# Attention: two of 32 score rows go through ScalarE and GpSimd on their way to the maximum

## The chip, the cores and the metric

The kernel runs on one core of a Trainium2 chip. The core has TensorE (PE, matmuls; PEld is its weight load), VectorE (DVE), ScalarE (ACT), GpSimd (POOL) and SyncE (SP, here a queue of DMAs). The metric is the time of one execution on the device in microseconds; lower is better. The profile shows one execution with the start and the end of each instruction.

## The reference

The model is a chain of four blocks on `x` of shape 4 x 1024 x 128: attention with 16 heads of 8 columns and a Gaussian bias on the scores, a layer of 64 small experts, a linear attention, and a layer of 8 experts. The change is in the first block:

```python
scores = jnp.einsum('bhqd,bhkd->bhqk', q, k) / jnp.sqrt(jnp.float32(D))
scores = scores + G                      # G = -(j - P)**2 * 2 / Z**2, P and Z per head and query
probs = jax.nn.softmax(scores, axis=-1)
ctx = jnp.einsum('bhqk,bhkd->bhqd', probs, v)
```

The softmax needs the maximum of each query's 1024 scores before the exponential.

## The kernel before

Attention works on batch `b` (4) and group `u` of four heads (4 a batch); a group has two halves of 512 queries, so there are 32 half-groups. Each is worked through twice. **Once for the maxima:** the scores of 128 queries (one head) against 512 keys are one matmul into a PSUM bank, a *score row* here; a half-group has 4 heads x 4 query tiles x 2 key halves = 32 of them. VectorE reduces a row to 128 maxima in `mx` (L802), merges the two key halves into `mrow` (L781), TensorE turns it (L664), ScalarE copies the result into `mT` (L743), and a DMA writes it into a spare row of the query operand (L592), so that the second pass subtracts the maxima in its matmul. **Once for the context:** scores with keys on the partitions (L676), two heads to a 1024-wide piece; the exponential on ScalarE (L758); the product with the values (L695). Every half-group TensorE turns the context (L650), and VectorE divides by the sums (L789, L796).

The two passes are interleaved: while one half-group is in its second pass, the next one's rows are in their first. A half-group's second pass has eight steps of two score pairs; I call eight steps, counted from the wait for the maxima's DMA, a *beat*, and number its steps 0 to 7. A step's order on TensorE is: score pair, score rows *a* and *b*, values, score pair, rows *c* and *d*, values. Row 0b is row b of step 0. A half-group's rows stand in steps 5 to 7 of one beat and 0 to 4 of the next. The turn of the context stands in step 2 behind b, and all of step 2's first values behind it; the turn of the maxima stands in step 6 between a and b.

The order is written out by hand in a list of events (`Ring`): each event has a place in steps (`lo + k + 0.1, 0.2, 0.6, 0.7` for a, b, c, d), a kind (`X` a row, `M` the turn of the maxima, `C` that of the context), and the events take three PSUM banks in turn. So an event's matmul waits until the third event before it has left its bank: `tp_free` from VectorE for `X` and `C`, `m_copied` from ScalarE for `M` (L640 to L647). All engines run through the same list in order.

VectorE in one beat: 32 rows, one merge behind row 4d, the division behind 2b. ScalarE: 16 exponentials, one copy of the context (128x512) and one of the turned maxima. GpSimd has nothing in the stage but the sum of values and bias for a later group, once every two beats (L413).

Of the kernel before, what the change touches and what calls it, by code (L numbers as in the profile page):

```python
# [434 lines left out]
class Ring:  # L435
# [6 lines left out]
    def __init__(self, events, after=None, b=None):  # L442
        self.events, self.after = sorted(events, key=lambda x: x[0]), after
        if after is None:
            self.at = self.filled = self.by_dve = 0
        elif b is None:
            self.at, self.filled = after.at + len(after.events), after.filled + after.count("MXC")
            self.by_dve = after.by_dve + after.count("XC")
        else:

            assert len(self.events) % self.BANKS == 0
            self.at = after.at + len(after.events)
            self.filled = (b - 1) * self.count("MXC") + (after.filled + after.count("MXC"))
            self.by_dve = (b - 1) * self.count("XC") + (after.by_dve + after.count("XC"))

    def count(self, kinds, n=None):
# [3 lines left out]
        return (self.at + n) % self.BANKS  # L460

    def full(self, n):
        return self.filled + self.count("MXC", n + 1)

    def emptied(self, n):
        return self.by_dve + self.count("XC", n + 1)
# [8 lines left out]
def attend(nc, t, sem, ps):  # L475

    ctx = ExitStack()
    with ctx:  # L478
        def sb(name, shape, dt=F32):
            return ctx.enter_context(nc.sbuf_tensor(name, shape, dt))  # L480
# [10 lines left out]
        qT, kT, loaded = t["aqT"], t["akT"], t["loaded"]  # L491
        probs = sb("probs", [P, SLOTS, 2, QH])
        mx = sb("mx", [P, GH, TB, 2])
        mrow = sb("mrow", [P, GH, HT], F32R)
        mT = [sb(f"mT{i}", [GH * HT, P], F32R) for i in range(2)]
        ctxT = [sb(f"ctxT{i}", [P, QH]) for i in range(2)]
# [4 lines left out]
        f32 = lambda ap: ap.bitcast(F32)  # L501

        (s_ready, p_ready, pv_done, half_copied, tp_full, tp_free, m_copied, m_in, dve_own, dve_c,
         zeroed) = (sem("p2_" + n) for n in (
             "scores_ready", "probs_ready", "pv_done", "half_copied", "tp_full", "tp_free",
             "maxima_copied", "maxima_in", "dve_steps", "den_ready", "rows_zeroed"))
        block = ctx.enter_context(nc.Block())

        def maxima(w, steps):
            lo = HS * (w - 1) - LEAD
            out = []
            for j in range(GH * HT * 2):
                k, r = divmod(j, 4)
                if k in steps:
                    out.append((lo + k + (0.1, 0.2, 0.6, 0.7)[r], "X", w,
                                ((2, 3, 0, 1)[r], w % 2 * HT + k // 2, k % 2)))
            return out


# [1 line left out]
        def maxima_turned(w):  # L523
            return [(HS * w - LEAD + 1.2, "M", w, None)]
# [4 lines left out]
        ALL, EARLY, LATE = range(HS), range(LEAD), range(LEAD, HS)  # L529
        LAST_ROWS = maxima(0, ALL)[-1][3]  # L530

        FIRST = maxima(0, ALL) + maxima_turned(0) + maxima(1, EARLY)

        def batch_events(first, last):
            out = [] if first else context_turned(-1)
# [25 lines left out]

        for r in (first_ring, batch0, ring_of(1, False, False)):
            assert all(x[1] == "X" for x in r.events[-Ring.BANKS:])

        def batches(eng, body):

# [51 lines left out]
        @block.gpsimd  # L618
        def _(pool):
            for b in range(2, B):  # L620
                split_operands(pool, t, b)
            with pool.Fori(1, B) as b:
                for u in range(NG):

                    pool.wait_ge(pv_done, (b * NG + u - NG + 1) * STEPS)
                    build_values(pool, t, bass.ds(b * TB, TB), u)

        @block.tensor
        def _(e):
            def event(b, ring, n):  # L630

                _, kind, u, at = ring.events[n]
                if kind == "-":
                    return
                bank = tp[ring.bank(n)]
                m = ring.before(n)
                if m < 0:
                    if ring.after is not None:

                        e.wait_ge(tp_free, ring.by_dve + (m + 1))  # L640
                else:
                    _, was, w, half = ring.events[m]
                    if was == "M":
                        e.wait_ge(m_copied, b * HALVES + w + 1)
                    else:
                        e.wait_ge(tp_free, ring.emptied(m))
                if kind == "C":  # L647
                    e.wait_ge(half_copied, b * 2 * NG + u + 1)
                    for i in range(4):
                        last = e.transpose(bank[:, i * P:(i + 1) * P], ctxT[u % 2][:, i * P:(i + 1) * P],  # L650
                                           t["ident"][:])
                elif kind == "X":
# [13 lines left out]
                last.then_inc(tp_full, 1)  # L666
# [66 lines left out]
        @block.scalar  # L733
        def _(a):
            def maxima_rows(b, ring, n):

                u = ring.events[n][2]
                bank = tp[ring.bank(n)]
                a.wait_ge(tp_full, ring.full(n))
                if ring.after is not None and (ring is not batch0 or u >= 2):  # L740

                    a.wait_ge(m_in, (b * HALVES + u - 1) * 16)
                a.activation(mT[u % 2][:], bank[0:GH * HT, 0:P], ACT.Copy).then_inc(m_copied, 1)  # L743

            def context(b, u):

                a.wait_ge(pv_done, b * BS + 8 * (u + 1))
                a.activation(ctxT[u % 2][:], ctxp[:], ACT.Copy).then_inc(half_copied, 1)

            def body(b, first, last):  # L750
                ring = ring_of(b, first, last)
                rows = [n for n, x in enumerate(ring.events) if x[1] == "M"]
                for n in range(2 * BS):
                    k = n // 2
                    a.wait_ge(s_ready, b * 2 * BS + n + 1)
                    if n % 2 == 0 and (k >= 4 or not first):
                        a.wait_ge(pv_done, b * BS + k - 3)
                    a.activation(probs[:, n % SLOTS, :, :], scores[:, n % 2, :, :], ACT.Exp)\  # L758
                        .then_inc(p_ready, 1)
                    while rows and ring.events[rows[0]][0] < k + (1 if n % 2 else 0.5):  # L760
                        maxima_rows(b, ring, rows.pop(0))
                    if n % 2 == 0 and k % 8 == 1 and (k > 1 or not first):
                        context(b, k // 8 - 1)
                if last:
                    context(b, 2 * NG - 1)

            for n, x in enumerate(first_ring.events):
                if x[1] == "M":
                    maxima_rows(0, first_ring, n)
            batches(a, body)  # L770

        @block.vector
        def _(dve):
            def row_maxima(b, w, ring, n):

                dve.wait_ge(tp_free, ring.emptied(n))
                if ring.after is not None:

                    dve.wait_ge(m_copied, b * HALVES + w)
                half = mx[:, :, w % 2 * HT:(w % 2 + 1) * HT, :]  # L780
                dve.tensor_tensor(mrow[:], half[:, :, :, 0], half[:, :, :, 1], ALU.max).then_inc(dve_own, 1)  # L781

            def event(b, ring, n):
# [15 lines left out]
                elif kind == "X":  # L799
                    dve.wait_ge(tp_full, ring.full(n))  # L800
                    h, i, c = at
                    dve.reduce_max(mx[:, h, i, c:c + 1], bank[:], X_AXIS).then_inc(tp_free, 1)  # L802
                    if at[0] == LAST_ROWS[0] and at[1] % HT == LAST_ROWS[1] and at[2] == LAST_ROWS[2]:
                        row_maxima(b, u, ring, n)

            def body(b, first, last):
                ring = ring_of(b, first, last)
                for n in range(len(ring.events)):
                    event(b, ring, n)

            for n in range(len(first_ring.events)):
                event(0, first_ring, n)
            batches(dve, body)
CH = 4
NC = NT // CH
# [1991 lines left out]
```

## Time and profile before

| | us |
|---|---|
| median of 3 runs (lowest, highest) | 1424.55 (1422.68, 1428.94) |
| the profiled execution, its span | 1423.5, 1421.7 |
| span from 200 to 600: PE, DVE, ACT, POOL busy, of 400 | 394.1, 380.1, 318.3, 6.6 |
| reductions of score rows (L802): count, mean | 1024, 0.680 |
| exponentials (L758): count, mean | 512, 1.026 |
| first and last merge of maxima (L781) | 77.1, 738.9 |

Busy time says how long an engine had an instruction in it. Matmuls are pipelined, so busy PE is not PE at its peak. In the timeline rows below, a line is a run of like instructions with its count; an idle time in brackets stands ahead of the first of them and names what ended it. Matmuls of one step overlap, and so do successive reductions by a little.

### The profile page before, as it was taken

Reading aid. Unit: us, or ns where it says so; the run is one execution under the profiler, and the core shown is the slowest. Engines: PE = TensorE matmul, PEld = TensorE weight load, DVE = VectorE, ACT = ScalarE, POOL = GpSimd, SP = SyncE. Lnnn points to the kernel's source line nnn. Section 1 sums busy time; section 2 is a strip of 40 time slices with the busy share of each in tenths; the row PEclk is TensorE's granted clock in tenths of the full one; section 3 lists DMA queues with packets and bytes.
Section 4 is the critical chain, followed back from the end, with each engine's and each line's share of the span. In section 5 each row is a group of like instructions: output and inputs, shape, how many; then the busy total and the mean of one; then the engine's idle time right before and its main releaser. Section 6 shows DMA issues by size and latency. Waiting matters only on the chain. (4 is left out here: it accounts for less than half of the span.)

```text
span 1421.7 us, 26802 instructions
## 1 busy us (share of the span) xinstructions
PE 1231.5 (87%) x9363; PEld 704.4 (50%) x9363; DVE 1069.3 (75%) x2785; ACT 787.3 (55%) x1106; POOL 353.5 (25%) x343
## 2 busy tenths in 40 slices
PE   7999999999999999999997881277699599889993
PEld 4533444444444444444434551166256377778873
DVE  5588999999999999999972988533267555567565
ACT  5337878877878878777885550011155343244441
POOL 5410000000000000000001431675223325767552
PEclk9759999999999999999997995555799799899997
DMA  5714512212212211210110115383720001222244
GB/s 197 262 62 157 174 58 87 87 58 87 88 37 81 88 73 72 102 42 32 58 58 1 45 60 180 59 182 93 266 89 1 1 2 35 58 69 86 66 128 131
DMA packets 75021, 124.75 MB, mean 88 GB/s; under 512 B 11684, under 2 KB 46354, under 8 KB 74827
## 3 DMA queue, kind: packets, MB, share of 16 engines
q1 hardware_dynamic: 67787, 110.02, 22.7%
q0 software_dynamic: 7104, 13.02, 4.0%
q8 instruction: 78, 1.28, 0.4%
q14 instruction: 52, 0.43, 0.1%
HBM read 61.16 MB, written 66.29 MB: 90 GB/s over the span
## 5 line engine op out<-in xcount | busy, mean ns | idle before, releaser
L802 DVE TENSOR_REDUCE mx<-psum 128x1 f32<-128x512 f32 x1024 | 624.1, 680 | 37.9 <-PE psum L659 37.9
L758 ACT ACTIVATE probs<-psum 128x1024 f32<-128x1024 f32 x512 | 519.9, 1026 | 144.2 <-PE psum L676 144.2
L659 PE MATMUL psum<-akT,aqT 32*128 32x512 f32 x1024 | 387.5, 517 | 9.2 <-DVE mx L802 2.4
L695 PE MATMUL psum<-probs,vaug 128*32 128x256 f32 x4096 | 327.6, 398 | 0.1
L676 PE MATMUL psum<-aqT,akT 32*128 32x512 f32 x1024 | 260.7, 501 | 0.1
L659 PEld LDWEIGHTS psum<-akT,aqT 32*128 32x128 f32 x1024 | 179.0, 189 | 63.4 <-DVE mx L802 49.6
L676 PEld LDWEIGHTS psum<-aqT,akT 32*128 32x128 f32 x1024 | 97.2, 185 | 203.2 <-issue 184.7
L695 PEld LDWEIGHTS psum<-probs,vaug 128*32 128x32 f32 x4096 | 85.1, 109 | 124.3 <-ACT probs L758 59.8
L413 POOL TENSOR_TENSOR vaug<-vrows,bv_sb 128x256 f32<-128x256 f32 x16 | 11.5, 726 | 511.4 <-PE psum L695 511.4
L2089 POOL DMA_INDIRECT pair_rows<-yo,dest x78 | 77.6, 995 | 54.3 <-DVE dest L2588 40.7
L2080 POOL DMA_INDIRECT slot_rows<-slotrows,slot x64 | 62.2, 971 | 30.6 <-issue 15.4
L2596 DVE TENSOR_TENSOR hid<-sil,psum 128x256 f32<-128x256 f32 x78 | 32.7, 419 | 39.9 <-ACT sil L2403 39.9
L1631 PE MATMUL psum<-yk,ident 128*128 128x512 f32 x96 | 45.6, 627 | 18.6 <-DMA yk<-pick_rows 17.7
L2403 ACT ACTIVATE sil<-psum 128x256 f32<-128x256 f32 x78 | 30.0, 384 | 56.8 <-PE psum L2284 56.1
L2308 PE MATMUL psum<-down,hidT 128*128 x312 | 52.3, 290 | 0.0
L932 POOL TENSOR_TENSOR X<-X,bo 128x512 f32<-128x512 f32 x8 | 10.1, 1272 | 163.6 <-POOLq L478 162.8
L1409 PE MATMUL psum<-xgT,w1b 128*88 128x64 f32 x256 | 37.3, 341 | 10.6 <-ACT xgT L1438 5.5
L1438 ACT ACTIVATE xgT<-psum 128x512 f32<-128x512 f32 x8 | 4.8, 597 | 73.2 <-PE psum L1399 73.1
L1409 PEld LDWEIGHTS psum<-xgT,w1b 128*88 128x88 f32 x256 | 35.9, 252 | 13.6 <-ACT xgT L1438 8.1
L2397 ACT ACTIVATE xh<-psum 128x128 fp32r<-128x128 f32 x78 | 21.7, 278 | 35.5 <-PE psum L2263 35.5
L2308 PEld LDWEIGHTS psum<-down,hidT 128*128 128x128 f32 x312 | 40.7, 190 | 0.0
L1631 PEld LDWEIGHTS psum<-yk,ident 128*128 128x128 f32 x96 | 18.8, 202 | 40.8 <-issue 40.7
(304 smaller groups left out, 1820.3 us busy)
## 6 DMA issues: line engine op xcount, KB each, us to landing
slot_rows<-pads SPq DMA_DIRECT2D x32, 585.0 KB
pick_rows<-zeros SPq DMA_DIRECT2D x48, 256.0 KB
yk<-pick_rows SPq DMA_DIRECT2D x8, 1536.0 KB, 6.8
aqT<-query_operands SPq DMA_DIRECT2D x16, 512.0 KB, 3.7
akT<-key_operands SPq DMA_DIRECT2D x16, 512.0 KB, 4.6
xg<-slot_rows SPq DMA_DIRECT2D x78, 65.0 KB
query_operands<-qhi SPq DMA_DIRECT2D x8, 512.0 KB
key_operands<-khi SPq DMA_DIRECT2D x8, 512.0 KB
```

What stands on the lines that cost most here:

```text
L659: last = e.matmul(bank[:], qT[g][r, i * P:(i + 1) * P], kT[g][r, c * 512:(c + 1) * 512], start=True, stop=True)
L676: last = e.matmul(scores[:, n % 2, j, :], kT[g][r, kt * P:(kt + 1) * P], qT[g][r, hf * QH:(hf + 1) * QH], start=True, stop=True)
L695: last = e.matmul(ctxp[h * R:(h + 1) * R, q], vaug[g][:, kt, h, :], probs[:, (2 * k + h // 2) % SLOTS, h % 2, q], start=(kt == 0 and part ...
L758: a.activation(probs[:, n % SLOTS, :, :], scores[:, n % 2, :, :], ACT.Exp)\
L802: dve.reduce_max(mx[:, h, i, c:c + 1], bank[:], X_AXIS).then_inc(tp_free, 1)
L1409: last = e.matmul(ps[2 + 2 * a + g % 2][0:I0, x * CAP:(x + 1) * CAP], up_w[:, g % WB5, a, x * I0:(x + 1) * I0], xT[:, g % 2, x * CAP:(x + ...
L1631: last = e.matmul(ps[0][:], t["ident"][:], yk[c % YB][:, :, s * D:(s + 1) * D], start=(s == 0), stop=(s == K0 - 1))
L2080: pool.indirect_dma_start(out=t["slots"], out_offset=bass.IndirectOffsetOnAxis(ap=slot[:, c * CH + k, a:a + 1], axis=0), in_=rows[:, c % R ...
L2089: pool.indirect_dma_start(out=t["ypair"], out_offset=bass.IndirectOffsetOnAxis(ap=dest[:, n % (2 * YB):n % (2 * YB) + 1], axis=0), in_=yo[ ...
L2308: last = e.matmul(bank, hidT[:, n % 2, i * P:(i + 1) * P], w_down[:, bass.ds(expert[n] * F1 + i * D, D)], start=False, stop=(i == 1))
L2403: a.activation(sil[:, n % 2, :], ps[2 + n % 2][:, 0:F1], ACT.Silu).then_inc(sl, 1)
L2596: dve.tensor_tensor(hid[:, n % 2, :], sil[:, n % 2, :], ps[2 + n % 2][:, F1:2 * F1], ALU.mult)\
```

## The change

Of each half-group's rows, from the second half-group on, the second row of its steps 3 and 5 (0b and 2b of the beat) becomes an event of a new kind, `A`. TensorE multiplies it as before, at the same place in the order. ScalarE then copies the 128x512 bank into `wide` in SBUF. GpSimd halves the copy three times, from 512 to 64 columns, each halving as max(lower - upper, 0) + upper in three instructions that wait for each other. VectorE takes the maximum over what is left of both rows in one reduction, just before the merge. The bank of an `A` row is released by ScalarE's copy. The merge moves from behind the half-group's last row to as late as the ring allows. GpSimd's loop is written out, and builds a later group's values behind every other half-group's rows.

```diff
-            self.filled = (b - 1) * self.count("MXC") + (after.filled + after.count("MXC"))
+            self.filled = (b - 1) * self.count("MXCA") + (after.filled + after.count("MXCA"))
...
+        wide, over, left = sb("wide", [P, 2, 512]), sb("over", [P, 256]), sb("left", [P, 2, 64])
...
+        HEADS, WIDE_R, WIDE_STEPS = (2, 3, 0, 1), 1, (3, 5)
...
+                    wide_row = aside and r == WIDE_R and k in WIDE_STEPS
+                    out.append((lo + k + (0.1, 0.2, 0.6, 0.7)[r], "A" if wide_row else "X", w,
+                                (HEADS[r], w % 2 * HT + k // 2, k % 2)))
...
@@ gpsimd
-            with pool.Fori(1, B) as b:
-                for u in range(NG):
+            for w in range(1, B * HALVES):
+                for z in range(2):
+                    r = 2 * (w - 1) + z
+                    pool.wait_ge(wide_copied, r + 1)
+                    if z == 0 and w > 1:
+                        pool.wait_ge(wide_used, w - 1)
+                    for n in (256, 128, 64):
+                        step = 9 * r + {256: 0, 128: 3, 64: 6}[n]
+                        lower, upper = wide[:, z, 0:n], wide[:, z, n:2 * n]
+                        pool.tensor_tensor(over[:, 0:n], lower, upper, ALU.subtract).then_inc(halvings, 1)
+                        pool.wait_ge(halvings, step + 1)
+                        pool.tensor_scalar(over[:, 0:n], over[:, 0:n], 0.0, None, ALU.max).then_inc(halvings, 1)
+                        pool.wait_ge(halvings, step + 2)
+                        out = left[:, z, :] if n == 64 else lower
+                        pool.tensor_tensor(out, over[:, 0:n], upper, ALU.add).then_inc(halvings, 1)
+                        pool.wait_ge(halvings, step + 3)
+                b, u = divmod(w // 2 + 3, NG)
+                if w % 2 and 0 < b < B:
                     pool.wait_ge(pv_done, (b * NG + u - NG + 1) * STEPS)
-                    build_values(pool, t, bass.ds(b * TB, TB), u)
+                    build_values(pool, t, slice(b * TB, (b + 1) * TB), u)
@@ tensor, the wait for a bank
+                    elif was == "A":
+                        e.wait_ge(wide_copied, wide_count(b, w, half) + 1)
@@ scalar
+            def wide_row(b, ring, n):
+                _, _, w, at = ring.events[n]
+                m = wide_count(b, w, at)
+                a.wait_ge(tp_full, ring.full(n))
+                if m > 1:
+                    a.wait_ge(halvings, 9 * (m - 1))
+                a.activation(wide[:, m % 2, :], tp[ring.bank(n)][:], ACT.Copy).then_inc(wide_copied, 1)
@@ vector, row_maxima
                 dve.wait_ge(tp_free, ring.emptied(n))
                 if ring.after is not None:
+                    dve.wait_ge(halvings, (b * HALVES + w) * 18)
+                    cell = lo + w % 2 * HT * 2
+                    dve.reduce_max(flat[:, cell:cell + gap + 1:gap], left[:], X_AXIS).then_inc(wide_used, 1)
+                    dve.wait_ge(wide_used, b * HALVES + w)
                     dve.wait_ge(m_copied, b * HALVES + w)
...
-                    if at[0] == LAST_ROWS[0] and at[1] % HT == LAST_ROWS[1] and at[2] == LAST_ROWS[2]:
-                        row_maxima(b, u, ring, n)
+            def ring_events(b, ring):
+                turns = {}
+                for m, x in enumerate(ring.events):
+                    if x[1] == "M":
+                        rows = [n for n in range(m) if ring.events[n][1:3] == ("X", x[2])]
+                        turns[max(rows[-1], m - Ring.BANKS - 1)] = x[2]
+                for n in range(len(ring.events)):
+                    event(b, ring, n)
+                    if n in turns:
+                        row_maxima(b, turns[n], ring, n)
```

VectorE, about one beat of the first batch, before: `mx` are the maxima by row, `mrow` the merged ones, `rden` and `att` the division.

```order
L796 TENSOR_TENSOR att<-psum,rden 128x4x32 [waits operands_stored_0,p2_den_ready]
L802 TENSOR_REDUCE mx<-psum 128x1 [waits p2_tp_full] x10
L781 TENSOR_TENSOR mrow<-mx 128x16 [waits p2_maxima_copied,p2_tp_free]
L802 TENSOR_REDUCE mx<-psum 128x1 [waits p2_tp_full] x22
L789 RECIPROCAL rden<-psum 128x16 [waits p2_tp_full]
L796 TENSOR_TENSOR att<-psum,rden 128x4x32 [waits p2_den_ready]
```

The same place of the changed kernel; `left` is what the halvings leave.

```order
L844 TENSOR_TENSOR att<-psum,rden 128x4x32 [waits operands_stored_0,p2_den_ready]
L850 TENSOR_REDUCE mx<-psum 128x1 [waits p2_tp_full] x12
L824 TENSOR_REDUCE mx<-left 128x2 [waits p2_halvings,p2_tp_free]
L829 TENSOR_TENSOR mrow<-mx 128x16 [waits p2_maxima_copied,p2_wide_used]
L850 TENSOR_REDUCE mx<-psum 128x1 [waits p2_tp_full] x18
L837 RECIPROCAL rden<-psum 128x16 [waits p2_tp_full]
L844 TENSOR_TENSOR att<-psum,rden 128x4x32 [waits p2_den_ready]
```

The merge now stands behind two more rows (5a and 5b), with a reduction of `left` ahead of it, and 18 rows follow to the division in place of 22: two fewer because they are before the merge, two because they are gone.

ScalarE over the same beat, before: exponentials (`probs`), the copy of the context (`ctxT`) and of the maxima (`mT`).

```order
L758 ACTIVATE probs<-psum 128x1024 x6
L748 ACTIVATE ctxT<-psum 128x512
L758 ACTIVATE probs<-psum 128x1024 x10
L743 ACTIVATE mT<-psum 16x128
L758 ACTIVATE probs<-psum 128x1024 x6
```

And of the changed kernel, with the copies of 0b and 2b into `wide`.

```order
L774 ACTIVATE mT<-psum 16x128
L798 ACTIVATE probs<-psum 128x1024 x4
L783 ACTIVATE wide<-psum 128x512
L798 ACTIVATE probs<-psum 128x1024 x2
L788 ACTIVATE ctxT<-psum 128x512
L798 ACTIVATE probs<-psum 128x1024 x2
L783 ACTIVATE wide<-psum 128x512
L798 ACTIVATE probs<-psum 128x1024 x8
```

The copy of 0b stands two exponentials ahead of the context's copy, that of 2b two behind it.

## Rows read from the trace of the kernel before

**Rows 1.** Windows: start:end, length, busy us (count) PE, PEld, DVE, ACT, POOL; clock; DMA.

```profile
200.00:600.00 400.00, 394.12 (x3740) 168.62 (x3739) 380.12 (x665) 318.32 (x342) 6.55 (x9) 1.00 0.20 77
```

**Rows 2.** Timeline of VectorE, one beat: start us, length, engine, instruction, count [idle before].

```profile
399.23 0.68 DVE L802 TENSOR_REDUCE mx<-psum 128x1 f32<-128x512 f32 x1
399.94 0.18 DVE L781 TENSOR_TENSOR mrow<-mx 128x16 fp32r<-128x16 f32 x1
400.03 3.75 DVE L802 TENSOR_REDUCE mx<-psum 128x1 f32<-128x512 f32 x6
404.14 9.66 DVE L802 TENSOR_REDUCE mx<-psum 128x1 f32<-128x512 f32 x16 [0.35 <-PE psum L659]
...
414.82 6.07 DVE L802 TENSOR_REDUCE mx<-psum 128x1 f32<-128x512 f32 x10 [0.53 <-PE psum L659]
...
421.01 3.75 DVE L802 TENSOR_REDUCE mx<-psum 128x1 f32<-128x512 f32 x6
425.12 0.69 DVE L802 TENSOR_REDUCE mx<-psum 128x1 f32<-128x512 f32 x1 [0.35 <-PE psum L659]
```

**Rows 3.** Timeline of TensorE's matmuls, places in the same beat.

```profile
402.56 0.50 PE L659 MATMUL psum<-akT,aqT 32*128 32x512 f32 x1
...
403.57 0.49 PE L659 MATMUL psum<-akT,aqT 32*128 32x512 f32 x2
...
408.28 0.69 PE L659 MATMUL psum<-akT,aqT 32*128 32x512 f32 x2
...
409.48 0.69 PE L659 MATMUL psum<-akT,aqT 32*128 32x512 f32 x2
...
412.66 0.66 PE L650 MATMUL psum<-ident,ctxT 128*128 128x128 f32 x4
...
414.25 0.51 PE L659 MATMUL psum<-akT,aqT 32*128 32x512 f32 x2
```

**Rows 4.** Timeline of TensorE's weight loads, the turn of the context.

```profile
412.65 0.42 PEld L650 LDWEIGHTS psum<-ident,ctxT 128*128 128x128 f32 x4 [0.42 <-DVE mx L802]
```

**Rows 5.** Timeline of ScalarE in the same beat.

```profile
407.61 1.03 ACT L758 ACTIVATE probs<-psum 128x1024 f32<-128x1024 f32 x1 [0.17 <-PE psum L676]
...
410.01 1.02 ACT L758 ACTIVATE probs<-psum 128x1024 f32<-128x1024 f32 x1 [0.17 <-PE psum L676]
410.93 0.59 ACT L748 ACTIVATE ctxT<-psum 128x512 f32<-128x512 f32 x1
411.41 1.95 ACT L758 ACTIVATE probs<-psum 128x1024 f32<-128x1024 f32 x2
414.78 1.02 ACT L758 ACTIVATE probs<-psum 128x1024 f32<-128x1024 f32 x1 [1.43 <-PE psum L676]
```

**Rows 6.** Groups by form: smaller reductions of VectorE; busy us, mean ns | idle before.

```profile
L1150 DVE TENSOR_REDUCE gden<-xrow 128x4 f32<-128x256 f32 x8 | 3.3, 414 | 1.0 <-ACT xrow L984 1.0
L2487 DVE TENSOR_REDUCE inchunk<-mask 128x8 f32<-128x32 f32 x8 | 1.7, 210 | 0.8
```

**Rows 7.** Groups by form: instructions of GpSimd.

```profile
L932 POOL TENSOR_TENSOR X<-X,bo 128x512 f32<-128x512 f32 x8 | 10.1, 1272 | 163.6 <-POOLq L478 162.8
...
L2074 POOL TENSOR_TENSOR mean_rstd<-mean_rstd,neg_half 128x4 f32<-128x4 f32 x8 | 8.3, 1043 | 26.2 <-DVE mean_rstd L2457 26.1
```

**Rows 8.** Timeline of GpSimd at the stage's start: a cast, then the subtraction behind it.

```profile
75.11 1.04 POOL L367 CAST qhi<-att 128x1024 fp32r<-128x1024 f32 x1 [11.09 <-DMA query_operands<-colo]
76.29 2.35 POOL L368 TENSOR_TENSOR att<-att,qhi 128x1024 fp32r<-128x1024 f32 x1
```

**Rows 9.** Windows: the stage's start.

```profile
60.00:110.00 50.00, 48.30 (x189) 20.13 (x189) 43.58 (x71) 14.75 (x16) 10.58 (x7) 0.50 0.30 109
```

**Rows 10.** Timeline of VectorE beside that subtraction; mrow: count, ns min/median/max.

```profile
76.37 0.68 DVE L802 TENSOR_REDUCE mx<-psum 128x1 f32<-128x512 f32 x1
...
77.08 1.58 DVE L781 TENSOR_TENSOR mrow<-mx 128x16 fp32r<-128x16 f32 x1
...
L781 DVE TENSOR_TENSOR mrow<-mx x32: 174/175/1583, 77.1 to 738.9; 128x16 fp32r<-128x16 f32 x32
```

More of the change, by code:

```diff
@@ L446, in __init__ @@
         elif b is None:
-            self.at, self.filled = after.at + len(after.events), after.filled + after.count("MXC")
+            self.at, self.filled = after.at + len(after.events), after.filled + after.count("MXCA")
             self.by_dve = after.by_dve + after.count("XC")
@@ L462, in full @@
     def full(self, n):
-        return self.filled + self.count("MXC", n + 1)
+        return self.filled + self.count("MXCA", n + 1)
     def emptied(self, n):
@@ L503, in attend, with maxima @@
         (s_ready, p_ready, pv_done, half_copied, tp_full, tp_free, m_copied, m_in, dve_own, dve_c,
-         zeroed) = (sem("p2_" + n) for n in (
+         zeroed, wide_copied, halvings, wide_used) = (sem("p2_" + n) for n in (
              "scores_ready", "probs_ready", "pv_done", "half_copied", "tp_full", "tp_free",
-             "maxima_copied", "maxima_in", "dve_steps", "den_ready", "rows_zeroed"))
+             "maxima_copied", "maxima_in", "dve_steps", "den_ready", "rows_zeroed",
+             "wide_copied", "halvings", "wide_used"))
         block = ctx.enter_context(nc.Block())
-        def maxima(w, steps):
+        HEADS, WIDE_R, WIDE_STEPS = (2, 3, 0, 1), 1, (3, 5)
+        lo, gap = HEADS[WIDE_R] * TB * 2 + WIDE_STEPS[0], WIDE_STEPS[1] - WIDE_STEPS[0]
+        flat = mx[:].rearrange("p h i c -> p (h i c)")
+        def maxima(w, steps, aside=True):
             lo = HS * (w - 1) - LEAD
@@ L516, in maxima @@
                 if k in steps:
-                    out.append((lo + k + (0.1, 0.2, 0.6, 0.7)[r], "X", w,
-                                ((2, 3, 0, 1)[r], w % 2 * HT + k // 2, k % 2)))
+                    wide_row = aside and r == WIDE_R and k in WIDE_STEPS
+                    out.append((lo + k + (0.1, 0.2, 0.6, 0.7)[r], "A" if wide_row else "X", w,
+                                (HEADS[r], w % 2 * HT + k // 2, k % 2)))
             return out
@@ L530, in attend @@
         LAST_ROWS = maxima(0, ALL)[-1][3]
-        FIRST = maxima(0, ALL) + maxima_turned(0) + maxima(1, EARLY)
+        FIRST = maxima(0, ALL, False) + maxima_turned(0) + maxima(1, EARLY)
         def batch_events(first, last):
@@ L563, in attend, with wide_count @@
             assert all(x[1] == "X" for x in r.events[-Ring.BANKS:])
+        def wide_count(b, w, at):
+            k = 2 * (at[1] % HT) + at[2]
+            return 2 * (b * HALVES + w - 1) + WIDE_STEPS.index(k)
         def batches(eng, body):
@@ L651, in event @@
                                            t["ident"][:])
-                elif kind == "X":
+                elif kind in "XA":
                     h, i, c = at
@@ L751, in body @@
                 ring = ring_of(b, first, last)
-                rows = [n for n, x in enumerate(ring.events) if x[1] == "M"]
+                rows = [n for n, x in enumerate(ring.events) if x[1] in "MA"]
                 for n in range(2 * BS):
@@ L760, in body @@
                     while rows and ring.events[rows[0]][0] < k + (1 if n % 2 else 0.5):
-                        maxima_rows(b, ring, rows.pop(0))
+                        m = rows.pop(0)
+                        if ring.events[m][1] == "A":
+                            wide_row(b, ring, m)
+                        else:
+                            maxima_rows(b, ring, m)
                     if n % 2 == 0 and k % 8 == 1 and (k > 1 or not first):
@@ L802, in event, with body @@
                     dve.reduce_max(mx[:, h, i, c:c + 1], bank[:], X_AXIS).then_inc(tp_free, 1)
-                    if at[0] == LAST_ROWS[0] and at[1] % HT == LAST_ROWS[1] and at[2] == LAST_ROWS[2]:
-                        row_maxima(b, u, ring, n)
-            def body(b, first, last):
-                ring = ring_of(b, first, last)
+            def ring_events(b, ring):
[4 more added lines that the diff above has]
+                        turns[max(rows[-1], m - Ring.BANKS - 1)] = x[2]
                 for n in range(len(ring.events)):
                     event(b, ring, n)
-            for n in range(len(first_ring.events)):
-                event(0, first_ring, n)
+                    if n in turns:
+                        row_maxima(b, turns[n], ring, n)
+            def body(b, first, last):
+                ring_events(b, ring_of(b, first, last))
+            ring_events(0, first_ring)
             batches(dve, body)
```

## The prediction

> **What bounds the kernel now.** I read the engines' busy time over the attention stage first. Between 200 and 600 us VectorE is busy 380.1 of 400 us, TensorE 394.1 (its matmuls are pipelined, so that is no proof of a limit), ScalarE 318.3 and GpSimd 6.6 [rows 1]. By that row a kernel that takes work from VectorE and gives it to GpSimd should gain. So I then read VectorE's own timeline of one beat, to see whether its work is one unbroken queue that sets the pace. A beat is eight steps; the rows of a step are called a and b (after the first score pair) and c and d (after the second), as in the section on the kernel.
>
> The beat from 404.14 to 425.12 lasts 20.98 us and falls into two stretches, each begun by a reduction that waits for TensorE, 0.35 us at row 6c and 0.53 us at row 2c [rows 2]. Inside a stretch the reductions follow each other every 0.599 us ((9.66 - 0.68) / 15), the 0.68 us of one overlapping the next by 0.08.
>
> What ends a stretch is not VectorE's last instruction in it. **First stretch**, 6c to 2c: row 1d is the fourteenth reduction, it starts at 404.14 + 13 x 0.599 = 411.93 and ends at 412.61, and TensorE's turn of the context (L650), which needs that bank, starts at 412.66 [rows 3]; its weight load waits 0.42 us for VectorE [rows 4]. From there TensorE runs alone: the turn, two halves of values, the scores, and row 2c at 414.25, reduced at 414.82. The reductions of 2a and 2b, the reciprocal and the division by it lie beside this. **Second stretch**, 2c to 6c: ten reductions, the merge of the maxima (mrow, L781), then 5a to 5d. Row 5d starts at 421.01 + 3 x 0.599 = 422.81 and ends at 423.49; row 6b needs its bank and starts on TensorE at 402.56 + 20.98 = 423.54, 6c is issued 1.01 later (402.56 to 403.57) and reduced 0.57 after that [rows 2, 3]. Rows 6a and 6b lie beside this.
>
> So 4 of a beat's 32 reductions are already free, and the places of the two removed ones decide: they are 0b and 2b.
>
> **The change part by part.** *Row 2b* leaves VectorE behind 1d, where the turn of the context is what is awaited. It is worth 0: VectorE's 0.53 us of idle before 2c becomes longer.
>
> *Row 0b* lies inside the first stretch, but what follows it cannot come sooner. TensorE issues 0c at 408.28, behind values and scores [rows 3], and nothing there changes, because 0b is still multiplied, at the same place and behind the same bank. A reduction starts 0.57 us after its matmul where VectorE is idle (403.57 to 404.14, 414.25 to 414.82), so 0c can be reduced at 408.85. Before, it was at 404.14 + 8 x 0.599 = 408.93. Of the 0.60 us taken out, 0.52 becomes a hole, and the gain is 0.08 us. The five reductions from 0d to 1d then follow at 0.599 (1a arrives at 409.48 + 0.57 = 410.05 = 408.85 + 2 x 0.599, just in time), so the turn of the context comes 0.08 us earlier; 0.08 is also all the room that TensorE's rows had ahead of VectorE.
>
> *ScalarE* gets two 128x512 copies of about 0.59 us, the price of its copy of the context, which is the same shape [rows 5]. The one of 0b goes behind the exponential that starts at 407.61. A copy behind an exponential starts 0.92 after it (410.01 to 410.93) and the next exponential 0.48 after the copy (410.93 to 411.41). So the copy runs from 408.53 to 409.12, the next exponential starts at 409.01, and the one after it at 410.01 as before, when its scores are there. TensorE needs 0b's bank for 1a at 409.48: free. The copy of 2b falls into ScalarE's idle 1.43 us before 414.78, from about 413.3 to 413.85, and its bank is wanted for 2d at about 414.2. Cost 0; this cover is 0.36 us wide at 0b and 0.3 at 2b.
>
> *The merge* moves back by two rows, from behind 4d to behind 5b, and the reduction of the rests stands ahead of it with a wait of its own. Behind 4d the step to 5a shrinks from 0.80 (399.23 to 400.03) to 0.60: -0.20. Behind 5b, VectorE waits for 5b's end as it did for 4d's (0.71 from start to start, 399.23 to 399.94), reduces 128 elements, waits for that (0.03, as between 4d's end, 399.23 + 0.68, and mrow at 399.94), and 0.09 after mrow's start (399.94 to 400.03) comes 5c. The trace has no reduction of 128 elements; rows of 32 and of 256 take 0.21 and 0.41 [rows 6], and between them by length I take 0.30. Sum 0.71 + 0.30 + 0.03 + 0.09 = 1.13 in place of 0.60: +0.53. Queued behind it on VectorE are 5c and 5d, and for 5d's bank waits 6b, the end of the second stretch. So this is on the path: +0.53 - 0.20 = +0.33 us.
>
> *GpSimd* gets 18 small instructions a beat. Two inputs of 512 and 1024 elements take 1.27 and 2.35 us [rows 7, 8], 2.11 ns an element and 0.19 fixed; so 0.73, 0.46 and 0.33 for 256, 128 and 64, twice each: 3.04. The middle step has one input and one constant, which no row shows. Below stands the cast, 1.04 for 1024, which with the same 0.19 fixed is 0.83 ns an element and 0.94 for the three; above, the two-input price, 1.52, or, as the far end, the slow short operation of 1.04 each: 3.1. I take the cast, the nearest row with one input. Each step waits for the one before, 0.14 (75.11 + 1.04 to 76.29), nine times: 1.3. A row then takes 5.3 us (5.9; 7.4). Row 0b is begun at about 409.3 and done at 414.6, row 2b at 419.9, and every other time the values of a later group follow (256 elements, 0.73). VectorE asks for the rests when 5b ends: 2c at 414.74, 11 x 0.599, 0.68: 422.01. It is hidden with 2.1 us to spare; up to 6.35 us a row it stays so.
>
> Sum: 0.33 - 0.08 = +0.25 us a beat. mrow is made 32 times; the first is untouched, and the second lies in the stretch at clock 0.50, 1.2 GHz, in which VectorE is busy 43.6 of 50 us and has room [rows 9]. 30 beats: **+7.5 us**, 1423.5 (profiled execution, 1.8 of it outside the span) to 1431.0. The median of the runs, 1424.55, is 1.05 above the profiled one, so the forecast is **1432**.
>
> Bounds: the reduction of the rests at 0.21 or 0.41 gives -2.7 or +3.3 us; its wait at GpSimd's 0.14 in place of 0.03, +3.3; 0b at its whole price, 0.60 in place of 0.08, -15.6 (a rival below).
>
> **A rule against this change.** With GpSimd running a two-input instruction from 76.29 to 78.64, mrow took 1.58 us and ended with it, against 0.175 elsewhere, while a reduction beside the same instruction kept its 0.68 [rows 8, 10]. The Trainium skill, SBUF — State Buffer, "Who interferes with whom", says that VectorE and GpSimd share one pair of ports under an exclusive lock, which a VectorE instruction with two SBUF inputs needs and a reduction doesn't; the trace agrees at both. By it the halvings don't slow the reductions, but could hold mrow.
>
> **The rivals.**
> - *The load counts.* VectorE is 95% busy, so what leaves it leaves the path: 0.33 - 1.20 = -0.87 a beat, -26, 1398; if only 0b counts, 0.33 - 0.60 = -0.27, -8, 1416. It holds from the point where TensorE could issue 0c before 407.8. Against it: 0c's place behind values and scores. 0.08.
> - *The merge is free.* If 6b isn't what ends the second stretch, only the 0.08 remains: -2.4, 1422 (a beat in which something else, ScalarE or the maxima's way through memory, holds 6c). For it: the turn of the maxima stands ahead of 6b on TensorE; against: 6b starts 0.05 us behind 5d's end [rows 2, 3]. 0.17.
> - *GpSimd is late.* Above 6.35 us a row VectorE stands at the rests. At 7.4: 2 x 1.05 = 2.1 late, 30 times, +63 on the forecast, 1495; at 6.6, +15, 1447. 0.12.
> - *The ports.* Between 5.95 and 6.35 us a row, the building of values (0.73) lies over mrow in 15 beats: up to +11, 1443. For it: [rows 10]; against: 5.3. 0.08.
> - *The sum:* 1432, with 1427 to 1439 as its own range (the bounds of the rests' reduction and wait, and below also the 1.9 by which the fastest run lies under the median). 0.55.
>
> **How the numbers follow.** Half a per cent, 7 us, is about what a measurement tells from no change: below 1417.4 is faster, above 1431.7 slower. The sum lies on that edge, and its upper bounds reach further than its lower: 0.26 of its 0.55 go to no change, 0.29 to slower. GpSimd late and the ports add 0.20 to slower, the free merge 0.17 to no change. Of the load's 0.08, 0.06 is faster and 0.02 no change. Range 1421 to 1447: it leaves out the late GpSimd above 6.6 us and the load that counts.
>
> **What would show it.** Right: the beat at 21.2; VectorE's hole of about 0.5 before 0c and idle of some 0.9 before 2c; 1.1 from 5b to 5c; GpSimd done before VectorE asks. Wrong: a beat under 20.9 (the load counts), VectorE idle on GpSimd before the rests, mrow above 0.2, exponentials that TensorE waits for.

## The result, and the profile after

The changed kernel took 1429.06 us in the median of 21 runs (1423.99 to 1460.32), the kernel before 1424.34 us of 21 (1418.41 to 1432.92). The ratio is 1.0046, 95% interval 1.0029 to 1.0063: about 6.6 us slower (4.1 to 9.0; the two medians themselves lie 4.7 apart), on the edge of what a measurement tells from no change. The profiled execution that came with this result had TensorE at clock 0.50 for 146.8 us about the stage's start (57.6 to 204.4), took 1460.32 and is left out of the ratio, so the rows below are from the repeat of the same kernel in the first experiment (span 1435.0 us, against 1421.7).

Window 200 to 600, columns as in [rows 1]:

```profile
200.00:600.00 400.00, 385.53 (x3637) 163.56 (x3633) 356.41 (x628) 324.64 (x368) 182.49 (x344) 0.97 0.19 70
```

VectorE lost 23.7 us of its 380.1 busy, GpSimd went from 6.6 to 182.5, and the whole time grew. The busy share did not tell what the change was worth.

VectorE, one beat, which answers to [rows 2]; `L850` is the reduction of a row, `L824` that of the rests, `L829` the merge:

```profile
452.15 4.28 DVE L850 TENSOR_REDUCE mx<-psum 128x1 f32<-128x512 f32 x7 [0.35 <-PE psum L690]
456.84 4.29 DVE L850 TENSOR_REDUCE mx<-psum 128x1 f32<-128x512 f32 x7 [0.42 <-PE psum L690]
...
461.57 0.29 DVE L844 TENSOR_TENSOR att<-psum,rden 128x128 f32<-128x128 f32 x1
462.75 7.27 DVE L850 TENSOR_REDUCE mx<-psum 128x1 f32<-128x512 f32 x12 [0.89 <-PE psum L690]
470.05 0.29 DVE L824 TENSOR_REDUCE mx<-left 128x2 f32<-128x128 f32 x1
470.37 0.18 DVE L829 TENSOR_TENSOR mrow<-mx 128x16 fp32r<-128x16 f32 x1
470.47 2.56 DVE L850 TENSOR_REDUCE mx<-psum 128x1 f32<-128x512 f32 x4
473.38 1.89 DVE L850 TENSOR_REDUCE mx<-psum 128x1 f32<-128x512 f32 x3 [0.35 <-PE psum L690]
```

The beat from 452.15 to 473.38 is 21.23 us (20.98 before). The first stretch, 6c to 2c, is 462.75 - 452.15 = 10.60 in place of 10.68; the second, 2c to 6c, 10.63 in place of 10.30. So -0.08 and +0.33. Each removed row shows as an idle time: 0.42 ahead of 0c, where there was none (seven reductions from 452.15 take it to 452.15 + 7 x 0.599 = 456.34, and 0c starts at 456.84: 0.50 with the overlap), and 0.89 in place of 0.53 ahead of 2c. From 5b (462.75 + 11 x 0.599 = 469.34) to 5c (470.47) it is 1.13.

TensorE's matmuls, the same places as in [rows 3] (0c, turn of the context, 6b), with the turn of the maxima ahead of 6b:

```profile
456.28 0.70 PE L690 MATMUL psum<-akT,aqT 32*128 32x512 f32 x2
...
460.59 0.66 PE L681 MATMUL psum<-ident,ctxT 128*128 128x128 f32 x4
...
471.30 0.27 PE L695 MATMUL psum<-ident,mrow 128*16 128x128 f32 x1 [0.33 <-DVE mx L850]
471.80 0.50 PE L690 MATMUL psum<-akT,aqT 32*128 32x512 f32 x1 [0.24 <-DVE mx L850]
```

and the weight loads that wait there, as in [rows 4]:

```profile
460.58 0.42 PEld L681 LDWEIGHTS psum<-ident,ctxT 128*128 128x128 f32 x4 [0.41 <-DVE mx L850]
...
471.80 0.18 PEld L690 LDWEIGHTS psum<-akT,aqT 32*128 32x128 f32 x1 [0.45 <-DVE mx L850]
```

Counted from 6c's reduction, 0c is issued 4.13 later (4.14 before) and the turn of the context 8.44 later (8.52). The turn still waits for VectorE's row 1d, and 6b for 5d (470.47 + 0.599 + 0.68 = 471.75): the same two waits end the two stretches as before. What is new is TensorE's wait of 0.33 for the merge ahead of the turn of the maxima, which in the beat before had none:

```profile
402.20 0.28 PE L664 MATMUL psum<-ident,mrow 128*16 128x128 f32 x1
```

The turn ends at 471.57, ahead of 5d's reduction, so 6b does not wait for it.

ScalarE about the two copies into `wide`, as in [rows 5]:

```profile
455.62 1.02 ACT L798 ACTIVATE probs<-psum 128x1024 f32<-128x1024 f32 x1 [0.18 <-PE psum L707]
456.54 0.59 ACT L783 ACTIVATE wide<-psum 128x512 f32<-128x512 f32 x1
457.02 2.02 ACT L798 ACTIVATE probs<-psum 128x1024 f32<-128x1024 f32 x2
...
461.22 0.63 ACT L783 ACTIVATE wide<-psum 128x512 f32<-128x512 f32 x1
```

The copy of 0b starts 0.92 behind its exponential, the next exponential 0.48 behind the copy; the copy of 2b starts in the idle stretch ahead of 2c's scores. Only GpSimd waits for them.

GpSimd's groups of the halvings (columns: count | busy, mean ns | idle before), beside [rows 7, 8]:

```profile
L646 POOL TENSOR_SCALAR over<-over 128x256 f32<-128x256 f32 x62 | 52.4, 845 | 5.4
L644 POOL TENSOR_TENSOR over<-wide 128x256 f32<-128x256 f32 x62 | 45.2, 729 | 317.4 <-ACT wide L783 315.1
...
L646 POOL TENSOR_SCALAR over<-over 128x128 f32<-128x128 f32 x62 | 32.5, 524 | 5.4
...
L646 POOL TENSOR_SCALAR over<-over 128x64 f32<-128x64 f32 x62 | 22.5, 363 | 5.4
```

and its timeline in the beat above (first two and last of row 0b, first and last of row 2b):

```profile
457.21 0.73 POOL L644 TENSOR_TENSOR over<-wide 128x256 f32<-128x256 f32 x1 [9.47 <-ACT wide L783]
458.03 0.84 POOL L646 TENSOR_SCALAR over<-over 128x256 f32<-128x256 f32 x1
...
462.30 0.32 POOL L649 TENSOR_TENSOR left<-over,wide 128x64 f32<-128x64 f32 x1
462.69 0.73 POOL L644 TENSOR_TENSOR over<-wide 128x256 f32<-128x256 f32 x1
...
467.81 0.32 POOL L649 TENSOR_TENSOR left<-over,wide 128x64 f32<-128x64 f32 x1
```

A row takes 5.41 us (457.21 to 462.62) and 5.44. The rests are there at 468.13, VectorE asks at 470.02 (5b's end): 1.89 to spare. The division at 461.57, with one input in PSUM, keeps its 0.29 beside GpSimd.

### The profile page after: what moved, and what is told of

Read it like the earlier page. It is cut to its first block and busy times, and to the rows that moved or that the text cites. A ratio compares the mean times of both kernels' runs of the same rounds, so it can differ in the third digit from the quotient of the medians.

```text
span 1458.5 us, 27530 instructions
## 1 busy us (share of the span) xinstructions
PE 1258.9 (86%) x9363; PEld 709.2 (49%) x9363; DVE 1049.6 (72%) x2754; ACT 814.0 (56%) x1168; POOL 647.0 (44%) x901
## 5 line engine op out<-in xcount | busy, mean ns | idle before, releaser
L850 DVE TENSOR_REDUCE mx<-psum 128x1 f32<-128x512 f32 x962 | 593.4, 683 | 85.7 <-PE psum L690 85.5
L726 PE MATMUL psum<-probs,vaug 128*32 128x256 f32 x4096 | 349.8, 422 | 0.1
L707 PE MATMUL psum<-aqT,akT 32*128 32x512 f32 x1024 | 275.7, 531 | 0.1
L644 POOL TENSOR_TENSOR over<-wide 128x256 f32<-128x256 f32 x186 | 93.4, 502 | 355.7 <-ACT wide L783 343.7
L707 PEld LDWEIGHTS psum<-aqT,akT 32*128 32x128 f32 x1024 | 102.0, 195 | 223.8 <-issue 214.1
L646 POOL TENSOR_SCALAR over<-over 128x256 f32<-128x256 f32 x186 | 107.4, 577 | 16.3
L649 POOL TENSOR_TENSOR wide<-over,wide 128x256 f32<-128x256 f32 x124 | 73.3, 591 | 10.3
```

Of the source, the lines that this page charges most:

```text
L644: pool.tensor_tensor(over[:, 0:n], lower, upper, ALU.subtract).then_inc(halvings, 1)
L646: pool.tensor_scalar(over[:, 0:n], over[:, 0:n], 0.0, None, ALU.max).then_inc(halvings, 1)
L649: pool.tensor_tensor(out, over[:, 0:n], upper, ALU.add).then_inc(halvings, 1)
L707: last = e.matmul(scores[:, n % 2, j, :], kT[g][r, kt * P:(kt + 1) * P], qT[g][r, hf * QH:(hf + 1) * QH], start=True, stop=True)
L726: last = e.matmul(ctxp[h * R:(h + 1) * R, q], vaug[g][:, kt, h, :], probs[:, (2 * k + h // 2) % SLOTS, h % 2, q], start=(kt == 0 and part ...
```

## The experiments

Beats are from one merge to the next in each trace, the median over the stage; before has 20.97. Thirty of them are changed. Ratios are to the kernel before, run beside.

| run | us, median (lowest to highest, runs) | ratio, 95% | beat |
|---|---|---|---|
| changed kernel again | 1434.11 (1427.20 to 1439.65, 10) | 1.0061 (1.0041 to 1.0081) | 21.23 |
| copies only | 1425.50 (1418.99 to 1437.44, 12) | 1.0003 (0.9978 to 1.0028) | 20.90 |
| rests only | 1433.50 (1428.10 to 1440.80, 7) | 1.0055 (1.0025 to 1.0085) | 21.30 |
| early rows | 1418.41 (1411.38 to 1426.98, 12) | 0.9950 (0.9929 to 0.9971) | 20.74 |
| one step more on GpSimd | 1445.21 (1442.65 to 1449.89, 4) | 1.0152 (1.0112 to 1.0191) | 21.31, 21.50 |
| two steps more | 1541.51 (1537.64 to 1561.74, 4) | 1.0864 (1.0799 to 1.0929) | 24.43 |
| early rows, merge behind 5a | 1410.40 (1406.56 to 1416.62, 6) | 0.9902 (0.9870 to 0.9935) | 20.62 |

**The changed kernel again.** No edit; it gives the times their second sample and the trace read above.

> The changed kernel once more, for a profile in which TensorE's clock has risen by the start of the stage's third beat, as in the kernel before. The sum expects beats of 21.23 us against 20.98 from there on, 0.08 shorter from 6c to 2c and 0.33 longer from 2c to 6c, and 5 to 8 us on the whole time. If the difference came from the clock alone, beats at 2.4 GHz would be 20.98 long.

1.0061, within the interval of the result. Its beats are 21.23, 0.26 more than before, 30 times 7.8 us; the ratio says 8.7 (5.8 to 11.5). Its profiled span is 13.3 longer: 7.8 of it lie in the 30 beats from the second merge to the last (644.5 us, 636.7 before), as the sum has it, and 5.9 behind the last division of the stage (662.8, 656.9 before, with the same instructions), where the nine traces lie between 656.0 and 664.3, that of copies only at 662.0. One span decides nothing here; the beats do. In the stage a stretch at clock 0.50 (337.6 to 354.7) makes one beat 26.57. It begins 0.5 us behind a turn of the maxima for which TensorE stood 0.73, and another (515.1 to 518.5) 0.7 behind the second such turn; before's longest wait at a turn is 0.20. More on this stands under the two steps more.

**Copies only.** The two rows go through ScalarE's copy and nothing else is done with them: halvings and the rests' reduction are left out, and the maxima of those rows stay 0. The merge stays behind 5b.

```diff
-                for z in range(2):
...
-                    for n in (256, 128, 64):
...
-                    dve.wait_ge(halvings, (b * HALVES + w) * 18)
-                    dve.reduce_max(flat[:, cell:cell + gap + 1:gap], left[:], X_AXIS).then_inc(wide_used, 1)
...
+            dve.memset(mx[:], 0.0).then_inc(halvings, 1)
```

> ScalarE copies the two rows out, and nothing more is done with them: no halvings on GpSimd, no reduction of the rests (their maxima are left out of the result), the merge stays behind 5b. The hole theory (a reduction taken out of a stretch only leaves a hole, since TensorE issues the next row no sooner): 0.08 us a beat from 0b, 0 from 2b, 0 from the moved merge (0.20 less behind 4d, 0.20 more behind 5b), so -2.4 us, ratio 0.998. The load theory (what leaves VectorE leaves the path): 1.20 us a beat, -36 us, ratio 0.975.

VectorE, one beat:

```profile
439.62 4.28 DVE L828 TENSOR_REDUCE mx<-psum 128x1 f32<-128x512 f32 x7 [0.34 <-PE psum L674]
...
450.21 7.26 DVE L828 TENSOR_REDUCE mx<-psum 128x1 f32<-128x512 f32 x12 [0.88 <-PE psum L674]
...
460.51 4.28 DVE L828 TENSOR_REDUCE mx<-psum 128x1 f32<-128x512 f32 x7 [0.35 <-PE psum L674]
```

The first stretch is 10.59, the second, with the merge in it, 10.30 as before: taking 1.20 us of reductions off VectorE is worth 0.07 to 0.09 a beat, and moving the merge by two rows is worth nothing by itself. The load's rival is out. In the whole time 30 x 0.07 = 2 us can't be seen (1.0003, 0.9978 to 1.0028).

**Rests only.** All 32 rows are reduced as before and GpSimd does no halvings; a reduction of 128 zeros into a tile of its own stands ahead of the merge behind 5b.

```diff
-                    out.append((lo + k + (0.1, 0.2, 0.6, 0.7)[r], "A" if wide_row else "X", w,
+                    out.append((lo + k + (0.1, 0.2, 0.6, 0.7)[r], "X", w,
...
-                    dve.wait_ge(halvings, (b * HALVES + w) * 18)
-                    dve.reduce_max(flat[:, cell:cell + gap + 1:gap], left[:], X_AXIS).then_inc(wide_used, 1)
+                    dve.reduce_max(aside[:], left[:], X_AXIS).then_inc(wide_used, 1)
```

> All 32 rows are reduced by VectorE as before; the merge stands behind 5b, and ahead of it VectorE reduces 128 elements that are always zero into a tile that nobody reads; no copies, no GpSimd. The sum: +0.33 us a beat and nothing off it, +10 us, ratio 1.007. If the merge's place is not on the path: 0, ratio 1.000.

```profile
448.89 9.65 DVE L833 TENSOR_REDUCE mx<-psum 128x1 f32<-128x512 f32 x16 [0.34 <-PE psum L675]
...
459.57 7.26 DVE L833 TENSOR_REDUCE mx<-psum 128x1 f32<-128x512 f32 x12 [0.54 <-PE psum L675]
466.87 0.28 DVE L807 TENSOR_REDUCE aside<-left 128x2 f32<-128x128 f32 x1
...
470.19 2.48 DVE L833 TENSOR_REDUCE mx<-psum 128x1 f32<-128x512 f32 x4 [0.35 <-PE psum L675]
```

The first stretch is 10.68 as before, the second 10.62: the whole 0.32 of the reduction and its wait is on the path, and the beat is 0.33 longer. That rules out the free merge. This run and the one before it add up to the change: -0.07 + 0.33 = +0.26. That leaves nothing for the halvings: with them the stretches are 10.60 and 10.63, without them 10.59 (copies only) and 10.62 (here).

**Early rows.** If a removed row is worth only a hole, the rows should be those whose hole something can use, and the rests' reduction should stand where VectorE is idle anyway. Rows 5b and 6d of the beat are taken, from the third half-group on, the rests are reduced behind the division in step 2, and the merge goes back behind 4d.

```diff
-        HEADS, WIDE_R, WIDE_STEPS = (2, 3, 0, 1), 1, (3, 5)
+        HEADS, WIDE = (2, 3, 0, 1), ((0, 1), (1, 3))
...
+                    w = u + 2
+                    if FROM <= b * HALVES + w < B * HALVES:
+                        dve.wait_ge(halvings, (b * HALVES + w - FROM + 1) * 18)
+                        cell = lo + w % 2 * HT * 2
+                        dve.reduce_max(flat[:, cell:cell + gap + 1:gap], left[:], X_AXIS).then_inc(wide_used, 1)
...
-                        turns[max(rows[-1], m - Ring.BANKS - 1)] = x[2]
+                        turns[rows[-1]] = x[2]
```

> The same two copies and six halvings a beat for rows 5b and 6d, so that GpSimd is done before the next beat's step 2; the reduction of the rests stands behind the division there, where VectorE waits 0.53 us for 2c, and the merge stays behind 4d as before. If the cost of the change is the place of the rests' reduction, that cost is gone, and what is left is what two holes give: 0.08 us in the first stretch, 0.1 to 0.3 in the second (5c was 0.30 behind the earliest moment its matmul allowed), -5 to -11 us, ratio 0.992 to 0.997. If GpSimd or ScalarE cost something by themselves, the ratio is above 1.000.

```profile
430.41 0.28 DVE L851 TENSOR_REDUCE mx<-left 128x2 f32<-128x128 f32 x1
431.02 6.07 DVE L855 TENSOR_REDUCE mx<-psum 128x1 f32<-128x512 f32 x10 [0.34 <-PE psum L692]
...
438.11 2.71 DVE L855 TENSOR_REDUCE mx<-psum 128x1 f32<-128x512 f32 x4 [0.21 <-PE psum L692]
441.16 0.69 DVE L855 TENSOR_REDUCE mx<-psum 128x1 f32<-128x512 f32 x1 [0.34 <-PE psum L692]
```

The rests are reduced at 430.41, and VectorE still waits 0.34 for 2c: that reduction is now free. The second stretch is 441.16 - 431.02 = 10.14, 0.49 under the changed kernel's and 0.16 under the first kernel's; VectorE has 0.21 of idle behind 5a, where 5b was. The beat is 20.74, 30 x (20.97 - 20.74) = 7 us, and the ratio, 0.995, is 7.1 us (4.1 to 10.1). Its first stretch, in which 6d is gone, is 20.74 - 10.14 = 10.60, like that of the changed kernel without 0b: both rows that were taken there, each by itself, left a hole.

**One and two steps more on GpSimd.** The 256-column maximum against 0 is done twice (three times) in each row. It changes no value and adds 0.845 and a wait of 0.08 to 0.09 each time, so some 1.86 us a beat, against the 1.89 of slack; the diff is of one more.

```diff
+                        if n == 256:
+                            pool.tensor_scalar(over[:, 0:n], over[:, 0:n], 0.0, None, ALU.max).then_inc(halvings, 1)
+                            pool.wait_ge(halvings, step + 2)
...
-                    dve.wait_ge(halvings, (b * HALVES + w) * 18)
+                    dve.wait_ge(halvings, (b * HALVES + w) * 20)
```

> The changed kernel with GpSimd's 256-wide maximum against zero done twice a row (0.84 us and 0.09 of waiting), same result. A row takes 6.4 us in place of 5.5, and the rests are ready just as VectorE asks for them. The ports theory: in every other beat the building of values (0.73 us) then runs while the merge wants to, and the merge ends with it, 0.3 to 0.5 us later, as it did behind the 2.35 us subtraction; those beats are 21.5 to 21.7 long and the others 21.2 to 21.3, +4 to +9 us on the changed kernel. Without such a hold all beats stay at 21.23 and mrow at 0.18 us.

One more, VectorE at the merge, a beat in which GpSimd builds values and the next:

```profile
277.36 0.29 DVE L828 TENSOR_REDUCE mx<-left 128x2 f32<-128x128 f32 x1
277.68 0.42 DVE L833 TENSOR_TENSOR mrow<-mx 128x16 fp32r<-128x16 f32 x1
...
299.18 0.18 DVE L833 TENSOR_TENSOR mrow<-mx 128x16 fp32r<-128x16 f32 x1
```

and GpSimd's timeline there:

```profile
276.94 0.32 POOL L653 TENSOR_TENSOR left<-over,wide 128x64 f32<-128x64 f32 x1
277.33 0.73 POOL L413 TENSOR_TENSOR vaug<-vrows,bv_sb 128x256 f32<-128x256 f32 x1
```

The rests are ready at 277.26, 0.10 ahead of their reduction: the slack is used up, as its size said, and the beat grows by 0.08. In every other beat, as long as values are built (12 merges), the building now lies over the merge, which takes 0.42 and ends at 278.10, 0.04 behind GpSimd's 278.06; without that, 0.18. This is the ports' rival, seen once it has the place that it needs. The Trainium skill, SBUF — State Buffer, "Who interferes with whom", states it: "only the shared port pair causes contention, and it's an exclusive lock." The trace agrees; the reduction of the rests, with one input, kept 0.29 in both. The beats (18 of 0.34 and 12 of 0.53 over before) come to 12.5 us, 4.7 more than the changed kernel's and within what was expected. The whole time was not: 21.7 over before (16.0 to 27.2), so 13 to 15 over the changed kernel in place of 4 to 9. This profile also has beats of 27.12, 24.69 and 24.67 with stretches at clock 0.50 in them, where before, once its clock has risen, has two of 22.5. At 14 turns of the maxima TensorE stood 0.61 to 0.73, and behind 5 of them the clock fell; whether that is what the other runs lose stays open.

> The same with that maximum done three times a row, same result: a row takes 7.35 us, and the rests are ready 1.85 us after VectorE asks. If nothing hides GpSimd beyond the end of 5b, VectorE waits that long: beats of 23.1 us, and 23.5 where the values are built over the merge, +55 to +65 us on the changed kernel, ratio to before about 1.05. If the wait were hidden somewhere else, the beats would stay below 22.

Two more, VectorE at two merges that follow each other, the first without a wait ahead of it, the second with one:

```profile
325.60 0.17 DVE L836 TENSOR_TENSOR mrow<-mx 128x16 fp32r<-128x16 f32 x1
...
348.45 0.29 DVE L831 TENSOR_REDUCE mx<-left 128x2 f32<-128x128 f32 x1 [1.98 <-POOL left L656]
348.78 0.40 DVE L836 TENSOR_TENSOR mrow<-mx 128x16 fp32r<-128x16 f32 x1
```

windows of the stretch at full clock about the beat between them, and of the stretch at clock 0.50 that begins behind the second (columns as in [rows 1], the clock third from the end):

```profile
319.40:350.10 30.70, 27.45 (x269) 11.70 (x261) 26.76 (x48) 24.51 (x27) 16.78 (x30) 1.00 0.17 66
350.10:394.50 44.40, 43.51 (x286) 13.80 (x285) 29.09 (x49) 25.55 (x30) 16.14 (x27) 0.50 0.20 70
```

and TensorE at the turn of the maxima:

```profile
326.52 0.27 PE L702 MATMUL psum<-ident,mrow 128*16 128x128 f32 x1 [0.32 <-DVE mx L857]
...
457.18 0.37 PE L702 MATMUL psum<-ident,mrow 128*16 128x128 f32 x1 [2.54 <-DVE mx L857]
```

VectorE waits about 2 us for the rests (27 times, 42.6 us in all), and TensorE up to 2.5 for the merge (30 times, 53.2). The wait by itself is what was expected: the beat from the merge at 325.60 to that at 348.78 is 23.18. But only three beats are like that, and all three begin with a merge at which nothing waited (TensorE's idle ahead of the turn was 0.32 to 0.33 at 326.5, 484.6 and 758.5). In every beat up to 780 us at whose merge TensorE waited longer (0.59 to 2.54), there is a stretch at clock 0.50 (1.2 GHz) of 3.4 us or more, and the beat is 24.1 and up. The page's row of clocks, first before's, then this kernel's:

```profile
PEclk9759999999999999999997995555799799899997
```

```profile
PEclk9779988885887898979798989655589989989997
```

So the cost of lateness on GpSimd was sized right as a wait and missed as a fall of TensorE's clock, with which a beat is 0.9 to 8 us longer still. All nine traces bear on it, at turns of the maxima that TensorE reached at full clock (without the first and the last of a stage). Where it stood 0.87 us or more, the clock fell during the wait or within 2.5 us behind the turn's start at 25 of 25, all in this run; where it stood 0.59 to 0.74, at 10 of 21 (5 of 14 with one step more, 4 of 6 in the two traces of the changed kernel and in rests only, the one here); where it stood less than 0.42, at none of 218. That the standing still brings the fall is read from these counts; falls elsewhere in a beat occur in every kernel (two in before's stage after its rise), and no run holds TensorE up in another way.

**Early rows, merge behind 5a.** The early kernel leaves 0.21 of idle behind 5a. The merge fits in it.

```diff
-                        turns[rows[-1]] = x[2]
+                        turns[rows[-1] + 1] = x[2]
```

> The kernel with the early rows 5b and 6d and the rests reduced behind the division, and now the merge behind 5a in place of 4d, where VectorE waits 0.21 us for 5c. If the merge's 0.20 us on the path between 4d and 5a can go into that hole: 5a and 5d 0.20 sooner, 6b then held by 5d's reduction, 0.15 us a beat on 20.74, so 20.6, and 4 to 5 us, ratio to before 0.991 to 0.993. If TensorE's turn of the maxima, which needs the merge, then comes later: 20.74 or more, ratio 0.995 or more.

```profile
434.96 0.69 DVE L855 TENSOR_REDUCE mx<-psum 128x1 f32<-128x512 f32 x1 [0.35 <-PE psum L692]
...
445.57 6.67 DVE L855 TENSOR_REDUCE mx<-psum 128x1 f32<-128x512 f32 x11 [0.34 <-PE psum L692]
452.27 0.17 DVE L829 TENSOR_TENSOR mrow<-mx 128x16 fp32r<-128x16 f32 x1
452.68 2.57 DVE L855 TENSOR_REDUCE mx<-psum 128x1 f32<-128x512 f32 x4 [0.23 <-PE psum L692]
455.59 0.69 DVE L855 TENSOR_REDUCE mx<-psum 128x1 f32<-128x512 f32 x1 [0.35 <-PE psum L692]
```

The merge lies where 5b was, and VectorE still waits 0.23 for TensorE behind it. The beat is 20.63, the second stretch 10.02. This is the fastest of all the kernels, 0.9902 (0.9870 to 0.9935), 14.0 us under before (9.3 to 18.5), of which the beats give 10.5.

## Why the prediction was right

The forecast was 1432 by +0.25 us a beat; measured are 1429.06 and +0.26, and the direction stands by the interval. The beats hit it term by term; what GpSimd's steps cost was worked out wrong, and TensorE's clock was left out.

- *Row 0b, worth 0.08 with a hole of 0.52:* 0.08, and 0.50. TensorE issued 0c no sooner behind 6c's reduction (4.13, 4.14 before), and VectorE stood until it came; copies only shows the gain alone.
- *Row 2b, worth 0:* the idle before 2c grew from 0.53 to 0.89, and the turn of the context still waits for 1d.
- *The copies, worth 0:* that of 0b lies where the working put it, to 0.01, that of 2b within 0.1.
- *The merge and the rests, +0.33 on the path:* 10.63 against 10.30, and rests only shows it alone. From 5b to 5c 1.13 was forecast and is there; the reduction of the rests is 0.29 for 0.30.
- *GpSimd's row, 5.3:* 5.41 to 5.44, but by two errors that nearly cancel, so the fit is luck. The maximum against a constant was put at the cast's price, 0.94 for the three lengths; it takes 0.845 + 0.524 + 0.363 = 1.73, above even the two-input price of 1.52. The wait between dependent steps was put at 0.14; it is 0.08 (458.03 - 457.21 - 0.73 = 0.09). The two-input steps are 0.73, 0.46 and 0.32 as worked out. The slack, 2.1, is 1.89, and one step more on GpSimd, rows of 6.34 and 6.35, uses it up: 6.35 was the limit worked out.
- *The ports, priced at up to +11 by 0.73 in 15 beats:* no hold in the changed kernel. With one step more it is 0.24 of the merge and 0.19 of the beat, in 12 beats: 2.3.
- *The late GpSimd, priced by its wait alone:* past the slack's end TensorE's clock fell as well. With two steps more, some 1.9 past it, the whole time grew by 123 us (114 to 132; the medians lie 118 apart), where 30 beats of 23.18 would have made 66.
- *The whole time:* 30 x 0.26 = 7.8, measured 6.6 (4.1 to 9.0) and 8.7 (5.8 to 11.5) in the two samples. No term of the sum is for TensorE's clock. Its first rise in the stage comes at 113.3 us in before's trace, at 204.4 in the changed kernel's first and between 93.4 and 99.1 in the other seven; no run shows why. But the waits of 0.73 at two turns of the maxima, behind some of which the clock fell, are the change's own, by the later merge and the rests' reduction ahead of it (0.20 before, 0.41 in copies only, 0.73 in rests only); what they cost on average is not measured.

## What to carry to other kernels

Work taken from a busy engine is worth what the next instruction behind it can come forward, and where that one's input is issued by another engine behind other work, this is a hole and not a gain: look at which instruction ends the stretch, and at what it waits for. The added pieces cost in full if they stand inside such a stretch and nothing if they stand in a hole (0.32 of 0.32, and 0), so it pays to choose the removed pieces and the place of the added ones together; here the same work in other places went from +6.6 to -14.0 us. Slack of an engine that feeds the path is worth measuring in steps: beyond its end the loss here was larger than the wait.

## What the runs showed of the hardware beyond the expected

- On GpSimd a maximum of one input against a constant took longer than a subtraction of two inputs: 845 ns against 729 for 256 columns, 524 against 456 for 128, 363 against 322 for 64.
- Dependent steps on GpSimd followed each other 0.08 to 0.09 us after the end of the one before.
- A merge of 16 columns with two inputs in SBUF beside GpSimd's two-input instruction was held to its end (0.42 in place of 0.18), while the division, with one input in PSUM, kept 0.29 beside the halvings.
- With two steps more on GpSimd, in beats at whose merge TensorE stood for 0.59 to 2.54 us, mostly over 2, its granted clock was 0.50 for 3.4 us and more; in the three with waits of 0.32 to 0.33 and full clock at their start it did not fall.
- With one step more, TensorE stood 0.61 to 0.73 us at 14 turns of the maxima, and behind 9 of them the clock did not fall.
